# Layer 0 of a fused two-layer kernel: the residual is added by VectorE as one sum behind the third activation block, and TensorE's products of the rows with the identity are left out

## The chip, the cores and the metric

One core of one Trainium2 chip runs the whole program in one launch. The metric is device microseconds, the median of the timed executions; a profile of one further execution shows what each engine did. The engines are named as the profile names them: PE is TensorE's matmul side and PEld its weight load, DVE is VectorE, ACT is ScalarE, POOL is GpSimd, SP is SyncE.

## The reference, cut to what matters

```python
x = L0_attn_hidden_states                      # (2, 1024, 256), fp32
xn = _layernorm(x, axis=-1)
x = x + _L0_attn_ref(xn, ...) + _L0_ffn_ref(xn, ...)
xn = _layernorm(x, axis=-1)
x = x + _L1_attn_ref(xn, ...) + _L1_ffn_ref(xn, ...)
return x

# _L0_attn_ref: a memory read per head, then    out = combined @ Wo.T
# _L0_ffn_ref:  ff_gate = qdot(x, w_gating[0]); ff1 = qdot(x, w_gating[1])
#               outputs = qdot(gelu(ff_gate) * ff1, w_linear)        # fp8 operands
```

The line that the change concerns is the first sum: the residual x, the attention output of layer 0 and the feed-forward output of layer 0 are added, and the next layer norm works on the result.

## The kernel before, in words

The 2 x 1024 rows are worked in four stages n = 0 to 3, each of 512 rows (a chunk) as four tiles of 128 rows by 256 columns. A stage is layer 0 and then layer 1 for its chunk. The chunk's rows live in the tile `xg`, which holds x, then the sum of layer 0, then the sum of layer 1. In the trace the stages' layer 0 parts end near 95, 291, 566 and 752 us.

Each engine has its own instruction stream, written out by hand and in order; the streams meet at semaphores. `S["name"]` counts up once for each finished step, and `wait_ge` holds the engine's stream at that place. So what stands behind a waiting instruction waits too.

Layer 0 of a stage, as far as it matters here. The feed-forward part is worked in four blocks q = 0 to 3 of 256 hidden columns. For each, PE multiplies (`ffn0(q)`, L1374), ACT copies both halves out of PSUM and squares one (L581, L582, L586), DVE forms the inner polynomial (`gelu_inner`, L898 to L901), ACT takes the tanh (L593), and DVE finishes the activation (`gelu_outer`, L914, two times L919, L922), whose last instruction writes the block in fp8 and counts up `act8_ready`. When block q is there, PE multiplies it by the second feed-forward weight (L1444) into PSUM banks 4 and 5. The two row halves g = 0 and g = 1 have a bank each: PE first goes through all four blocks for g = 0, then through all four for g = 1 without a wait. Each finished half is copied by ACT to the bf16 tile `fb` (L618).

The attention part of layer 0 ends in `combT`, copied out of PSUM banks 6 and 7 by ACT. Then PE forms the attention output in banks 6 and 7. Before the change it first multiplies the four tiles of `xg` by the identity (L1427), so that the residual is in the banks already, and then adds the products with `wo0` (L1430), and counts up `y1_ready`. DVE's `add_feed_forward(g)` then sums the PSUM bank and `fb` into `xg` (L969), takes the statistics of the layer norm (L975, L978, L981), POOL forms the reciprocal root (L392), DVE normalises (L793), and PE transposes (L1304), which begins layer 1.

In stages 1 to 3 PE also works off the output projection of the previous stage's layer 1 inside layer 0: `output(i)` is 12 matmuls (L1294, L1295, L1296 with `GH`, `GL`), and `output(4, 5)` stands behind the attention output, `output(6)` ahead of block 3's product for g = 0. DVE adds these results to the other chunk's rows with L848. In stage 0 there is no previous stage; instead PE, ACT, DVE and POOL prepare weights (`prep(...)`: L1265 and L1276 on PE, L811 and L819 on DVE, L421 on POOL), and two of PE's weight products wait for DVE's L819, which stands behind the last activation block. Behind all of it PE issues a few dummy matmuls (`stay_awake`, L1327).

Of the kernel before, what the change touches and what calls it, by code (L numbers as in the profile page):

```python
# [11 lines left out]
NC = T // CH  # L12
TPC = CH // 128
KD = D // 128
# [23 lines left out]
def fused_two_layers(nc, x_in, const_in, wq0_in, wo0_in, mem_in, mnorm_in, mrow_in, bw_in, bwself_in,  # L38
# [3 lines left out]
    ALU, ACT, AX = mybir.AluOpType, mybir.ActivationFunctionType, mybir.AxisListType  # L42

    ctx = ExitStack()
    with ctx:
# [164 lines left out]
        def token_major(bank, t):  # L210

            return ps[:, bank + t // 2, (t % 2) * 256:(t % 2) * 256 + D]

        def token_major_all(bank):
            return ps[:, bank:bank + 2, :].rearrange("p b (t d) -> p (b t) d", t=2)
# [21 lines left out]
        link = sem("dve_link")  # L237
        names = """var_ready rstd_ready xn_ready xT_ready xnT_ready xq8_ready xsplit_ready q_ready e_ready sig_ready
        gu_ready gate_copied up_copied sq_ready inner_ready tanh_ready act8_ready norm_ready r_ready rbc_ready sn_ready comb_done
        combT_ready y0_ready y1_ready fb_ready ra_ready th_ready kvc_ready kvs_ready kss_ready knr_ready ktok_ready  # L240
        kT_ready kth_ready ktl_ready xaw_ready xawT_ready zh_ready zl_ready m_ready tt_ready hf_ready hh_ready hs_ready
        z_ready zw_ready z2T_ready z2h_ready z2l_ready y2_ready y2_added
        qp_ready qn_ready qc_ready qr_ready qrope_parts qt_ready qth_ready qtl_ready
# [509 lines left out]
        def _(dve):  # L753
# [11 lines left out]
            def linked(ins):  # L765

                k_link[0] += 1
                ins.then_inc(link, 1)
                dve.wait_ge(link, k_link[0])
# [82 lines left out]
            def layer0(n, prev):  # L852
# [104 lines left out]
                gelu_inner(3)  # L957
                prep(WD + 2)
                gelu_outer(2)
                gelu_outer(3)  # L960
                if prev is None:
                    query_weights_low(0)
                    query_weights_low(1)
                dve.wait_ge(S["y1_ready"], n + 1)

                def add_feed_forward(g):
                    dve.wait_ge(S["fb_ready"], 2 * n + g + 1)
                    ts = slice(2 * g, 2 * g + 2)
                    linked(v.tensor_tensor(xg[:, c, ts], token_major_all(6)[:, ts], fb[:, ts], ALU.add))  # L969

                for g in range(2):
                    add_feed_forward(g)
# [272 lines left out]
        def _(pe):  # L1245
# [84 lines left out]
            def layer0(n, prev):  # L1330
# [93 lines left out]
                prep(WD, WD + 1)  # L1424
                pe.wait_ge(S["combT_ready"], n + 1)
                for t in range(TPC):
                    mm(token_major(6, t), ident, xg[:, n % NC, t, :], start=t % 2 == 0, stop=False)  # L1427
                for t in range(TPC):
                    for k in range(KD):
                        last = mm(token_major(6, t), combT[:, k, t * 128:t * 128 + 128], wo0[:, k, :],  # L1430
                                  start=False, stop=k == KD - 1 and t % 2 == 1)
                last.then_inc(S["y1_ready"], 1)
                prep(WD + 2, WQ)
                output(4, 5)
# [423 lines left out]
```

## Time and profile before

| | |
|---|---|
| time before, median of 3 runs | 989.21 us (986.32 to 990.12) |
| the profiled execution's own time | 994.3 us |
| its span, first to last instruction | 992.5 us |
| mean granted clock of TensorE over the span | 0.982 of full speed |
| PE busy | 924.0 us (93%) |
| DVE busy | 766.3 us (77%) |
| ACT busy | 559.7 us (56%) |
| POOL busy | 291.8 us (29%) |

The median is the number that counts. The profiled execution was 5.1 us longer than the median, so a sum made in its trace is carried over as a ratio. Busy time of PE is modelled, since matmuls are pipelined: two consecutive matmuls overlap in the rows, and what one of them costs is the distance from start to start.

### The profile page before, as it was taken

To read this page: it belongs to the slowest core of one execution; us is meant where nothing else is said; L and a number is where in the kernel's file an instruction comes from. 1 tells how busy PE (TensorE), PEld (TensorE's weight loads), DVE (VectorE), ACT (ScalarE), POOL (GpSimd) and SP (SyncE) were. 2 spreads that over 40 slices of the span, in tenths; PEclk is the share of its full clock that TensorE was granted. 3 is DMA by queue.
4 is the path that set the end of the run, shared out by engine and by line. 5 is a ranking of instruction groups with operands and counts; after the bars stand their busy time and mean duration, and the time that the engine had idled before them with its cause. 6 is when DMAs were issued, how large, how long until landed. Compare 5 with 4: busy or idle time off the path is not lost.

```text
span 992.5 us, 24418 instructions
## 1 busy us (share of the span) xinstructions
PE 924.0 (93%) x8883; PEld 617.8 (62%) x9001; DVE 766.3 (77%) x1638; ACT 559.7 (56%) x1122; POOL 291.8 (29%) x376
## 2 busy tenths in 40 slices
PE   4797899999999989999999999999899998999998
PEld 2356466776575656666665746677665655666666
DVE  3766757887787679998977776788778578999993
ACT  1352335777433458787873434677632356878783
POOL 1421018554000652222220005755101172222221
PEclk9697999999999999999999999999999999999999
DMA  9404000000010000000000000000000000000000
GB/s 332 171 0 149 1 2 1 3 0 1 1 41 4 1 2 1 1 0 0 0 2 1 22 22 1 2 1 0 1 1 23 1 1 2 1 0 0 0 1 22
DMA packets 12581, 20.18 MB, mean 20 GB/s; under 512 B 1708, under 2 KB 10908, under 8 KB 12004
## 3 DMA queue, kind: packets, MB, share of 16 engines
q1 hardware_dynamic: 11716, 17.84, 5.2%
q10 hardware_dynamic: 800, 1.45, 0.4%
q8 instruction: 44, 0.72, 0.3%
q14 instruction: 21, 0.17, 0.1%
HBM read 17.19 MB, written 2.10 MB: 19 GB/s over the span
## 4 chain that ended last, share of the span: by engine, by line
PE 74%; DVE 13%; ACT 5%; issue 4%; POOL 1%; DMA 1%; DVEq 0%; ACTq 0%; POOLq 0%
PE ps L1295 6%; PE ps L1296 6%; PE ps L1651 6%; PE ps L1294 6%; PE ps L1652 5%; PE ps L1630 5%; PE ps L1650 5%; PE ps L1669 4%; PE ps L1687 3%; PE ps L1686 3%; PE ps L1688 3%; PE ps L1594 3%; PE ps L1406 2%; PE ps L1374 2%; PE ps L1360 2%
## 5 line engine op out<-in xcount | busy, mean ns | idle before, releaser
L701 ACT ACTIVATE arena<-ps 128x512 bf16<-128x512 f32 (+1 forms) x352 | 183.3, 521 | 94.1 <-PE ps L1669 71.1
L1154 DVE TENSOR_TENSOR arena<-ps,arena 128x512 bf16<-128x512 f32 (+1 forms) x352 | 204.4, 589 | 26.7 <-ACT ps L702 24.9
L1140 DVE TENSOR_REDUCE pm<-ps 128x1 f32<-128x512 f32 (+3 forms) x384 | 206.0, 550 | 24.4 <-PE ps L1630 11.0
L702 ACT ACTIVATE ps<-ps 128x512 f32<-128x512 f32 (+1 forms) x352 | 182.8, 519 | 0.0
L1686 PE MATMUL ps<-LAT,arena 128*128 128x65 bf16 x1152 | 141.6, 193 | 3.2 <-DVE arena L1154 2.4
L1687 PE MATMUL ps<-LAT,arena 128*128 128x64 bf16 x1152 | 142.3, 195 | 0.0
L1688 PE MATMUL ps<-LAT,arena 128*128 128x65 bf16 x1152 | 140.7, 191 | 0.0
L1651 PE MATMUL ps<-arena,KTH 128*128 (+4 forms) x384 | 125.0, 326 | 1.9
L1652 PE MATMUL ps<-arena,KTL 128*128 (+4 forms) x384 | 123.4, 326 | 0.0
L1686 PEld LDWEIGHTS ps<-LAT,arena 128*128 128x128 bf16 x1152 | 109.0, 96 | 17.7 <-DVE arena L1154 3.8
L1687 PEld LDWEIGHTS ps<-LAT,arena 128*128 128x128 bf16 x1152 | 107.9, 97 | 17.7
L1630 PE MATMUL ps<-KTH,arena 128*128 128x512 bf16 (+3 forms) x332 | 104.5, 317 | 10.3 <-DVE pm L1140 8.8
L1650 PE MATMUL ps<-arena,KTH 128*128 (+3 forms) x348 | 111.3, 320 | 0.1
L1688 PEld LDWEIGHTS ps<-LAT,arena 128*128 128x128 bf16 x1152 | 108.8, 99 | 0.0
L1669 PE MATMUL ps<-maxd,onesb 128*128 128x512 bf16 (+3 forms) x318 | 101.8, 320 | 1.1 <-POOL maxd L453 1.1
L474 POOL TENSOR_TENSOR arena<-arena,linv 128x256 f32<-128x256 f32 x64 | 39.2, 613 | 171.7 <-DVE linv L1159 170.3
L495 POOL TENSOR_TENSOR arena<-arena,const 128x256 f32<-128x256 f32 x64 | 46.5, 727 | 131.2 <-ACT arena L668 130.5
L668 ACT COPY arena<-ps 128x512 f32<-128x512 f32 x64 | 37.5, 585 | 59.8 <-PE ps L1296 59.8
L453 POOL TENSOR_TENSOR maxd<-identb,nm 128x512 bf16<-128x512 bf16 x32 | 33.3, 1039 | 98.7 <-DVE nm L1147 62.4
L392 POOL TENSOR_TENSOR rstd<-ve,nhalf 128x2 f32<-128x2 f32 x16 | 11.6, 734 | 157.1 <-DVE ve L981 150.4
L1633 PE MATMUL ps<-maskb,identb 128*128 128x128 bf16 x256 | 55.9, 218 | 1.3
L1652 PEld LDWEIGHTS ps<-arena,KTL 128*128 128x128 bf16 x384 | 37.5, 98 | 26.4
(261 smaller groups left out, 2171.2 us busy)
## 6 DMA issues: line engine op xcount, KB each, us to landing
xg<-x_dram SPq DMA_DIRECT2D x4, 512.0 KB, 4.0
arena<-wg_dram SPq DMA_DIRECT2D x1, 2048.0 KB, 13.4
arena<-wqT_dram SPq DMA_DIRECT2D x1, 2048.0 KB, 10.7
arena<-wo_dram SPq DMA_DIRECT2D x1, 2048.0 KB, 9.3
out_dram<-xg SPq DMA_DIRECT2D x4, 512.0 KB, 3.0
arena<-wgu_dram SPq DMA_DIRECT2D x1, 1376.0 KB, 13.5
const<-const_dram ACTq DMA_DIRECT2D x1, 1088.0 KB, 12.7
arena<-wl_dram SPq DMA_DIRECT2D x1, 1024.0 KB, 16.6
```

Of the source, the lines that this page charges most:

```text
L701: nc.scalar.activation(PH[:, p, cols], s, ACT.Exp)
L702: nc.scalar.activation(s, s, ACT.Exp).then_inc(S["ph_ready"], 1)
L1140: v.tensor_reduce(pm[:, par, at:at + 1], ps[:, bank, 0:w], AX.X, ALU.max, negate=True) \
L1154: v.tensor_tensor(PL[:, p, cols], ps[:, score_bank(c, u), cols], PH[:, p, cols], ALU.subtract) \
L1630: last = mm(ps[:, bank, 0:w], query(QTH, h, t, t + 1), KTH[:, half * 512:half * 512 + w], start=True, stop=half < c)
L1650: mm(dst, KTH[:, key], qh, start=k == 0, stop=False)
L1651: mm(dst, KTH[:, key], ql, start=False, stop=False)
L1652: mm(dst, KTL[:, key], qh, start=False, stop=False)
L1669: last = mm(ps[:, score_bank(c, u), at:at + (TPC - t0) * 128], onesb[:, :], maxd[:, par, t0:TPC, :].rearrange("p t c -> p (t c)"), start=F ...
L1686: mm(dst[:, 0:65], PH[:, p, tok], LAT[:, j, 0:65], start=u == 0 and t == 0, stop=False)
L1687: mm(dst[:, 0:64], PH[:, p, tok], LAT[:, j, 65:129], start=False, stop=False)
L1688: last = mm(dst[:, 0:65], PL[:, p, tok], LAT[:, j, 0:65], start=False, stop=u == NU - 1 and t == TPC - 1)
```

## The change

On PE the four matmuls of each stage with the identity (L1427) go, and the products with `wo0` now open the accumulation. On DVE one sum of the whole chunk, `xg = xg + PSUM banks 6 and 7`, stands between the third and the fourth activation block, behind a wait for `y1_ready`, with a new semaphore `y1_added`. The two later sums now add `fb` to `xg` and read no PSUM. The line numbers of DVE's code below the new sum move by two.

```diff
@@ VectorE, layer0
                 gelu_inner(3)
                 prep(WD + 2)
                 gelu_outer(2)
+                dve.wait_ge(S["y1_ready"], n + 1)
+                v.tensor_tensor(xg[:, c], xg[:, c], token_major_all(6), ALU.add).then_inc(S["y1_added"], 1)
                 gelu_outer(3)
                 if prev is None:
                     query_weights_low(0)
                     query_weights_low(1)
-                dve.wait_ge(S["y1_ready"], n + 1)
+                dve.wait_ge(S["y1_added"], n + 1)
 
                 def add_feed_forward(g):
                     dve.wait_ge(S["fb_ready"], 2 * n + g + 1)
                     ts = slice(2 * g, 2 * g + 2)
-                    linked(v.tensor_tensor(xg[:, c, ts], token_major_all(6)[:, ts], fb[:, ts], ALU.add))
+                    linked(v.tensor_tensor(xg[:, c, ts], xg[:, c, ts], fb[:, ts], ALU.add))
@@ TensorE, layer0
                 pe.wait_ge(S["combT_ready"], n + 1)
                 for t in range(TPC):
-                    mm(token_major(6, t), ident, xg[:, n % NC, t, :], start=t % 2 == 0, stop=False)
-                for t in range(TPC):
                     for k in range(KD):
                         last = mm(token_major(6, t), combT[:, k, t * 128:t * 128 + 128], wo0[:, k, :],
-                                  start=False, stop=k == KD - 1 and t % 2 == 1)
+                                  start=k == 0 and t % 2 == 0, stop=k == KD - 1 and t % 2 == 1)
                 last.then_inc(S["y1_ready"], 1)
```

In stage 1 DVE's stream stands as follows before the change, from the third activation block (its L914) to the first sum; `xg` are the chunk's rows, `ps` is PSUM, and the tiles of the activation are cut from `arena`.

```order
L914 TENSOR_SCALAR arena<-arena 128x1024 [waits tanh_ready]
L919 TENSOR_TENSOR arena<-arena 128x1024 [waits dve_link] x2
L922 TENSOR_SCALAR arena<-arena 128x1024 [waits dve_link]
L914 TENSOR_SCALAR arena<-arena 128x1024 [waits tanh_ready]
L919 TENSOR_TENSOR arena<-arena 128x1024 [waits dve_link] x2
L922 TENSOR_SCALAR arena<-arena 128x1024 [waits dve_link]
L969 TENSOR_TENSOR xg<-ps,arena 128x512 [waits fb_ready,y1_ready]
```

After the change the same place reads:

```order
L914 TENSOR_SCALAR arena<-arena 128x1024 [waits tanh_ready]
L919 TENSOR_TENSOR arena<-arena 128x1024 [waits dve_link] x2
L922 TENSOR_SCALAR arena<-arena 128x1024 [waits dve_link]
L961 TENSOR_TENSOR xg<-xg,ps 128x1024 [waits y1_ready]
L914 TENSOR_SCALAR arena<-arena 128x1024 [waits tanh_ready]
L919 TENSOR_TENSOR arena<-arena 128x1024 [waits dve_link] x2
L922 TENSOR_SCALAR arena<-arena 128x1024 [waits dve_link]
L971 TENSOR_TENSOR xg<-xg,arena 128x512 [waits fb_ready,y1_added]
```

The new sum stands ahead of the four instructions of the fourth activation block, and the wait for `y1_ready` has moved up with it.

On PE, stage 1, the place where the attention output is formed reads before the change:

```order
L1374 MATMUL ps<-arena,wg 128x512 x7
L1427 MATMUL ps<-xg,const 128x256 [waits combT_ready]
L1427 MATMUL ps<-xg,const 128x256 x3
L1430 MATMUL ps<-wo,arena 128x256 x8
L1294 MATMUL ps<-GH,arena 128x256 [waits out_added]
```

and after it:

```order
L1376 MATMUL ps<-arena,wg 128x512 x7
L1430 MATMUL ps<-wo,arena 128x256 [waits combT_ready]
L1430 MATMUL ps<-wo,arena 128x256 x7
L1296 MATMUL ps<-GH,arena 128x256 [waits out_added]
```

Four matmuls are gone, the wait for `combT_ready` has passed to the first product with `wo0`, and nothing else has changed its place.

## Rows read from the trace of the kernel before

**Rows 1.** The page: busy time of the engines, and the chain that ended last.
```profile
PE 924.0 (93%) x8883; PEld 617.8 (62%) x9001; DVE 766.3 (77%) x1638; ACT 559.7 (56%) x1122; POOL 291.8 (29%) x376
PE 74%; DVE 13%; ACT 5%; issue 4%; POOL 1%; DMA 1%; DVEq 0%; ACTq 0%; POOLq 0%
```

**Rows 2.** Timeline of PE in stage 3: start, us, engine, line, operation, count, idle before.
```profile
732.23 1.90 PE L1374 MATMUL ps<-arena,wg 128*128 128x512 fp8e4 x8 [0.30 <-ACT arena L582]
734.09 1.99 PE L1427 MATMUL ps<-xg,const 128*128 128x256 f32 x8
735.92 3.62 PE L1430 MATMUL ps<-wo,arena 128*128 128x256 f32 x16
739.37 0.27 PE L1294 MATMUL ps<-GH,arena 128*128 128x256 bf16 x1
...
741.99 1.47 PE L1444 MATMUL ps<-wl,arena 128*128 128x256 fp8e4 x12
743.30 0.27 PE L1294 MATMUL ps<-GH,arena 128*128 128x256 bf16 x1
...
744.61 2.35 PE L1444 MATMUL ps<-wl,arena 128*128 128x256 fp8e4 x20
```

**Rows 3.** Timeline of PE in stages 1 and 2, the same two places.
```profile
273.74 1.99 PE L1427 MATMUL ps<-xg,const 128*128 128x256 f32 x8
...
284.27 2.35 PE L1444 MATMUL ps<-wl,arena 128*128 128x256 fp8e4 x20
...
549.30 1.99 PE L1427 MATMUL ps<-xg,const 128*128 128x256 f32 x8
...
559.83 2.35 PE L1444 MATMUL ps<-wl,arena 128*128 128x256 fp8e4 x20
```

**Rows 4.** Timeline of DVE in stage 3.
```profile
739.34 0.42 DVE L914 TENSOR_SCALAR arena<-arena 128x1024 bf16<-128x1024 bf16 x1
...
741.25 0.69 DVE L922 TENSOR_SCALAR arena<-arena 128x1024 fp8e4<-128x1024 bf16 x1
741.86 0.42 DVE L914 TENSOR_SCALAR arena<-arena 128x1024 bf16<-128x1024 bf16 x1
742.31 1.42 DVE L919 TENSOR_TENSOR arena<-arena 128x1024 bf16<-128x1024 bf16 x2
743.76 0.69 DVE L922 TENSOR_SCALAR arena<-arena 128x1024 fp8e4<-128x1024 bf16 x1
745.94 0.69 DVE L969 TENSOR_TENSOR xg<-ps,arena 128x512 f32<-128x512 f32 x1 [1.48 <-ACT arena L618]
...
748.14 0.68 DVE L969 TENSOR_TENSOR xg<-ps,arena 128x512 f32<-128x512 f32 x1
```

**Rows 5.** Timeline of ACT in stage 3, its two copies of the feed-forward halves.
```profile
745.25 0.58 ACT L618 CAST arena<-ps 128x512 bf16<-128x512 f32 x1 [4.73 <-PE ps L1444]
747.00 0.58 ACT L618 CAST arena<-ps 128x512 bf16<-128x512 f32 x1 [1.16 <-PE ps L1444]
```

**Rows 6.** One line of DVE: L1097, layer 1's sum of chunk and PSUM.
```profile
L1097 DVE TENSOR_TENSOR xg<-xg,ps x4: 1220/1221/1222, 142.2 to 787.2; 128x1024 f32<-128x1024 f32 x4
```

**Rows 7.** Timeline of DVE and POOL in stage 0, around the third activation block.
```profile
75.62 1.04 DVE L922 TENSOR_SCALAR arena<-arena 128x1024 fp8e4<-128x1024 bf16 x1
76.59 0.89 DVE L914 TENSOR_SCALAR arena<-arena 128x1024 bf16<-128x1024 bf16 x1
77.51 1.42 DVE L919 TENSOR_TENSOR arena<-arena 128x1024 bf16<-128x1024 bf16 x2
...
75.44 1.74 POOL L421 TENSOR_TENSOR WDL<-arena,WDH 128x256 bf16<-128x256 f32 x2 [3.31 <-ACT WDH L545]
```

**Rows 8.** Timeline of PE in stage 0: the product that waits for DVE, and the last block products.
```profile
80.31 3.55 PE L1276 MATMUL ps<-arena 128*128 128x64 f32 x16 [2.44 <-DVE WQL L819]
...
87.81 3.33 PE L1444 MATMUL ps<-wl,arena 128*128 128x256 fp8e4 x16
```

**Rows 9.** Windows: us, busy and count of PE, PEld, DVE, ACT, POOL, then PEclk, DMA share, GB/s.
```profile
77.00:80.40 3.40, 0.96 (x9) 0.65 (x8) 3.30 (x6) 0.60 (x1) 0.19 (x1) 1.00 0.02 5
80.40:83.80 3.40, 3.40 (x17) 3.40 (x18) 0.45 (x1) 0.00 (x0) 0.00 (x0) 0.51 0.86 278
356.10:359.50 3.40, 1.51 (x12) 0.85 (x10) 1.37 (x3) 0.58 (x1) 2.51 (x4) 1.00 0.01 2
```

**Rows 10.** Timeline of POOL's short powers and of DVE beside them.
```profile
747.98 0.71 POOL L392 TENSOR_TENSOR rstd<-ve,nhalf 128x2 f32<-128x2 f32 x1 [43.33 <-DVE ve L981]
...
299.76 1.11 POOL L431 TENSOR_TENSOR arena<-arena,nhalf 128x4 f32<-128x4 f32 x1 [9.14 <-DVE arena L1039]
...
299.93 0.28 DVE L1042 TENSOR_TENSOR arena<-arena,const 128x128 f32<-128x128 f32 x1
300.45 0.42 DVE L1044 TENSOR_TENSOR arena<-arena 128x256 f32<-128x256 f32 x1
```

More of the change, by code:

```diff
@@ L239, in fused_two_layers @@
         gu_ready gate_copied up_copied sq_ready inner_ready tanh_ready act8_ready norm_ready r_ready rbc_ready sn_ready comb_done
-        combT_ready y0_ready y1_ready fb_ready ra_ready th_ready kvc_ready kvs_ready kss_ready knr_ready ktok_ready
+        combT_ready y0_ready y1_ready y1_added fb_ready ra_ready th_ready kvc_ready kvs_ready kss_ready knr_ready ktok_ready
         kT_ready kth_ready ktl_ready xaw_ready xawT_ready zh_ready zl_ready m_ready tt_ready hf_ready hh_ready hs_ready
```

## The prediction

> **What bounds the kernel now.** I read the page first. PE is busy 93% of the span and holds 74% of the chain that ended last, DVE 77% and 13% [rows 1]. A reader could stop there and subtract matmuls. That average covers mostly the attention of layer 1, and the change lies elsewhere, so the next view is the timeline of layer 0, engine by engine, in the stretch between the last feed-forward product of the first kind (L1374) and the first sum (L969). From the start of L1427 to block 3's L1444 are 10.53 us in stages 1 and 2 and 10.52 in stage 3 [rows 2, 3], so one stage stands for three; I work with stage 3.
>
> PE runs through that stretch without a gap: L1427 starts at 734.09, L1430 at 735.92, output(4, 5) at 739.37, the products of blocks 0 to 2 at 741.99, output(6) at 743.30 and block 3's product at 744.61 [rows 2]. DVE runs without a gap too: the third activation block starts at 739.34, its L922 at 741.25, the fourth block starts at 741.86 and its L922 ends at 743.76 + 0.69 = 744.45 [rows 4]. So block 3's product on PE, at 744.61, begins 0.16 us after DVE has delivered what it multiplies. Of this a weight load of about 0.1 us has to come first (PE's matmuls of this kind are spaced by 1.31 / 12 = 0.11 us, from 741.99 to 743.30 [rows 2]). The two engines arrive at the same moment, and either of them being late would make block 3's product late. Behind it DVE is idle for 1.48 us, until ACT has copied the first half out of PSUM [rows 4, 5].
>
> Where DVE's third and fourth blocks come from decides whether DVE can get earlier. They hang on ACT's copies of L1374's result and on the tanh, all of which stand ahead of, or beside, the matmuls that the change removes. So DVE gets nothing from an earlier PE here.
>
> **The change part by part.**
>
> What it removes: four fp32 matmuls per stage, 8 passes in the trace. From the start of L1427 to the start of L1430 are 735.92 - 734.09 = 1.83 us [rows 2], 7.3 us in four stages. L1430 with its wait takes 739.37 - 735.92 = 3.45 us, so after the change it begins at 734.09 and output(4, 5) at 737.54. That sequence takes 741.99 - 739.37 = 2.62 us, so the products of blocks 0 and 1 begin at 740.16 and end at 741.03. Block 2 needs the third activation, which ends at 741.25 + 0.69 = 741.94 [rows 4], and DVE's place for that isn't moved. PE stands 0.9 us. Block 2's product then ends near 742.5, output(6) near 743.8, and PE is at block 3's product 0.8 us earlier than before. The remaining 1.0 us went into the wait for block 2. Even without any new sum, DVE's fourth block (744.45) would hold PE there. The removal is therefore worth nothing at this point: the engine that gets faster arrives at a wait whose end doesn't move.
>
> What it adds: one DVE sum of 128x1024 fp32, from SBUF and PSUM to SBUF. The same operation with the same shapes is L1097 in layer 1: 1.221 us, and 1.220 to 1.222 in four cases [rows 6]. Consecutive DVE instructions that don't depend on each other overlap by 0.08 us (L922 at 741.25 lasts 0.69, L914 starts at 741.86 [rows 4]), so the sum moves the fourth block by 1.221 - 0.08 = 1.14 us. Its own wait is over: y1_ready comes at about 737.9 after the change, and the sum would start at 741.86.
>
> What is queued behind it: the four instructions of the fourth block. Their L922 now ends at 744.45 + 1.14 = 745.59. PE waits for it with a weight load and the matmul behind, so block 3's product starts near 745.73 instead of 744.61: 1.12 us later. From there the chain has no reserve. Block 3's product, ACT's copy (745.25), L969 (745.94), statistics, L969 of the second half (748.14), POOL's power and the normalisation follow each other directly. The second ACT copy, which ends at 747.58, has 0.56 us in hand, and moves with the rest since its 16 matmuls stand behind block 3's product [rows 4, 5]. Layer 1 begins with what comes out of this, and its first matmuls wait for it. I take 1.1 us per stage, with 0.9 as the lower end (all of the 0.16 us counted as slack) and 1.2 as the upper. DVE's idle 1.48 us in front of L969 stay what they were: the new sum, which alone would fit into them, is placed ahead of the work that everyone waits for.
>
> The two later sums read xg instead of PSUM. The size is the same, 128x512, and the trace has such sums with both inputs in SBUF at 0.28 us for 128 and 0.42 us for 256 columns [rows 10], a straight line that gives 0.70 for 512, against 0.69 now [rows 4]. I take 0. A price between -0.1 and +0.1 us over the four stages isn't excluded.
>
> Stage 0 differs, since POOL works there. DVE's L922 of the third block takes 1.04 us instead of 0.69, and the L914 behind it 0.89 instead of 0.42, while POOL's L421 runs until 75.44 + 1.74 = 77.18 [rows 4, 7]. After the change the new sum stands at 76.59. DVE sums with a PSUM input don't show such a stretching anywhere (L1097's four cases lie within 0.002 us [rows 6]), so I take 1.14 us for it. The L914 behind it then begins at 77.73, when POOL has ended, and L919 follows after 0.45 us instead of 0.92. The fourth block is late by 1.14 - 0.47 = 0.67 us. If the stretching passes to the new sum, it is 1.14 or more. PE waits 2.44 us for DVE's L819 behind that block [rows 8], so the delay goes to the chain in full. PE idles longer there, and it is already at half clock in these products: the granted clock is 1.00 while PE is 0.96 of 3.40 us busy, and 0.51 in the next stretch [rows 9]. A longer pause can't lower it further, but can shift when it comes back. I take 0.7 us, between 0 and 2.
>
> Sum: 0.7 + 3 x 1.1 = 4.0 us, from 0 + 3 x 0.9 = 2.7 to 2 + 3 x 1.2 = 5.6. The profiled execution would go from 994.3 to 998.3 us, a span of 996.5. The ratio 1.0040 on the median of 989.21 gives **993.2 us**. About 0.5% (4.9 us) is what a measurement of this kernel can tell from no change, so the likeliest outcome is a small loss that may be read as "the same".
>
> **A rule that is weighed against the trace.** POOL's power L392 of the first half runs from 747.98 to 748.69, and DVE's second sum begins inside it, at 748.14 [rows 4, 10]. Before, that sum had one SBUF input. Now it has two. Elsewhere, DVE's L1042 and L1044 have two SBUF inputs and run inside POOL's L431, a power of the same kind, and they take 0.28 and 0.42 us, with no stretching [rows 10]. Charging nothing therefore follows from the rows. The Trainium skill (SBUF — State Buffer, the section Who interferes with whom) says that a tensor_tensor with both inputs in SBUF contends with a GpSimd operation that reads SBUF, and that the one which comes second blocks fully. By that rule the second sum would end late by what is left of POOL's operation. The stretched bf16 operations of stage 0 fit the rule; the two rows beside L431 don't.
>
> **The rivals.**
>
> *PE bounds this stretch after all, faster.* What speaks for it is the 93% of the page and a chain that lies on PE through L1427 and L1430. What speaks against it is DVE's end at 744.45. It needs DVE's fourth block to end at least 1.8 us before PE wants it, and it decides if the sum hides and PE's gain passes through: 4 x 1.83 = 7.3 us less, ratio 0.9927, 982.0 us. Chance 0.06.
>
> *The sum is hidden or given back, about no change.* For this something independent of the chain would have to take up the delay, such as a different clock in stage 0. Between -1.5 and +2.5 us, 989.7 us. Chance 0.13.
>
> *The second sum waits for POOL.* 748.69 - 748.14 = 0.55 us in each of four stages, 2.2 us on top of 4.0: ratio 1.0062, 995.4 us. Chance 0.10.
>
> *The clock falls in stages 1 to 3.* PE now stands 0.9 us before block 2 and then 745.73 - 743.8 = 1.9 us before block 3. At half clock 16 matmuls of L1444 take 3.33 us [rows 8] against 2.35 for 20 at full clock [rows 2]. That and the first matmuls of layer 1 would cost some 3 us a stage, 9 us in three, on top of 4.0: 1002 us. Against it: with 1.51 of 3.40 us busy the clock stayed at 1.00 at 356 us [rows 9], and the new stretch from 742.3 to 745.7 holds 1.5 us of work. Chance 0.06.
>
> **How the numbers follow.** The main case has 0.65, with a range of its own from 991 to 995.5 us. The whole range has to hold 8 in 10. I leave out the case of the clock, that of PE as the bound and the rims, and with the spread of the three runs before (3.8 us) it goes from 988.5 to 997.5. Slower by over 0.5% means above 994.2, which lies not quite halfway from the likeliest time to the main case's upper end: I give it 0.14 of that case's 0.65. The POOL case adds 0.09, the clock 0.06 and the rims 0.02, together 0.31. Faster by over 0.5%: 0.06. The rest, 0.63, is the same.
>
> **What would show it right or wrong.** In the profile after, stages 1 to 3 should show PE with two new idle times, near 0.9 us before block 2's L1444, released by DVE's L922, and near 1.9 us before block 3's. DVE should be without a gap from L898 of the fourth block to its L922, the new L961 at 1.22 us in between, and 1.5 us idle before the first L971 as before. L971 should take 0.69 us. From the start of L1430 to the first L971 should pass 745.94 + 1.1 - 734.09 = 12.9 us, against 745.94 - 734.09 = 11.8 from the start of L1427 now. In stage 0 the fourth block's L914 should be back to about 0.42 us. I am wrong if L961 starts late (then y1_ready is its bound), if PE has no wait before block 3, if L971 is over 0.8 us, or if the granted clock in the three stages leaves 1.00.

## The result, and the profile after

| | median | lowest to highest | executions |
|---|---|---|---|
| before | 988.12 us | 985.76 to 995.35 | 20 |
| after | 996.73 us | 990.33 to 1002.64 | 20 |

The ratio is 1.0076, 95% interval 1.0056 to 1.0097: slower, by 7.5 us where 4.0 were forecast, and inside the stated range, 0.8 us from its upper end. The ratios given here are estimates over all executions of a comparison, not quotients of the two medians (that would be 1.0087 here). The spread is part of the result. The fastest executions lie 4.6 us apart (990.33 - 985.76), near the forecast; the medians lie 8.6 us apart.

The page of the changed kernel, busy times and the chain:

```profile
PE 923.0 (93%) x8969; PEld 610.4 (62%) x8969; DVE 769.3 (78%) x1642; ACT 560.1 (56%) x1122; POOL 292.4 (29%) x376
PE 71%; DVE 16%; ACT 5%; issue 4%; POOL 1%; DMA 1%; DVEq 0%; ACTq 0%; POOLq 0%
```

DVE's share of the chain went from 13% to 16% and PE's from 74% to 71% [rows 1]. The span of this execution is 991.9 us against 992.5 before, which looks like no loss. It isn't comparable as it stands: the third activation block of stage 0 begins at 67.89 us here and at 73.73 before. The kernel before was profiled in an execution whose TensorE stayed at half clock from 33 to 53 us, the changed one from 32 to 42, in a part of the program that both share. In stages 1 to 3 the clock is full in layer 0, so distances there can be compared; in stage 0 they can be only where no matmul is on the way.

PE's timeline in stage 3, the same places as [rows 2]:

```profile
730.55 1.90 PE L1376 MATMUL ps<-arena,wg 128*128 128x512 fp8e4 x8 [0.30 <-ACT arena L582]
732.41 3.72 PE L1430 MATMUL ps<-wo,arena 128*128 128x256 f32 x16
738.59 1.04 PE L1444 MATMUL ps<-wl,arena 128*128 128x256 fp8e4 x8
740.32 0.61 PE L1444 MATMUL ps<-wl,arena 128*128 128x256 fp8e4 x4 [0.69 <-DVE arena L922]
743.96 2.36 PE L1444 MATMUL ps<-wl,arena 128*128 128x256 fp8e4 x20 [1.73 <-DVE arena L922]
```

DVE's, the same places as [rows 4]:

```profile
737.66 0.42 DVE L914 TENSOR_SCALAR arena<-arena 128x1024 bf16<-128x1024 bf16 x1
...
739.57 0.69 DVE L922 TENSOR_SCALAR arena<-arena 128x1024 fp8e4<-128x1024 bf16 x1
740.17 1.21 DVE L961 TENSOR_TENSOR xg<-xg,ps 128x1024 f32<-128x1024 f32 x1
741.30 0.42 DVE L914 TENSOR_SCALAR arena<-arena 128x1024 bf16<-128x1024 bf16 x1
...
743.21 0.69 DVE L922 TENSOR_SCALAR arena<-arena 128x1024 fp8e4<-128x1024 bf16 x1
745.30 0.69 DVE L971 TENSOR_TENSOR xg<-xg,arena 128x512 f32<-128x512 f32 x1 [1.39 <-ACT arena L618]
...
747.50 0.68 DVE L971 TENSOR_TENSOR xg<-xg,arena 128x512 f32<-128x512 f32 x1
```

Read the two side by side. PE has lost its 1.83 us of identity products and shows two waits, 0.69 and 1.73 us, both ended by DVE's L922. DVE is without a gap from the third block to the last L922, with the sum of 1.21 us in it, and then idle for 1.39 us. From the first matmul behind L1376 to the last block's L1444 are 743.96 - 732.41 = 11.55 us, against 10.52 before [rows 2]: 1.03 us longer, and 11.55 and 11.56 us in stages 1 and 2.

POOL's power of the first half stands beside DVE's second sum:

```profile
747.34 0.71 POOL L392 TENSOR_TENSOR rstd<-ve,nhalf 128x2 f32<-128x2 f32 x1 [44.36 <-DVE ve L983]
```

It runs until 748.05; the sum that begins at 747.50 takes 0.68 us, as it did with one SBUF input. In stage 0, DVE's third and fourth block, and POOL beside them:

```profile
69.78 1.04 DVE L922 TENSOR_SCALAR arena<-arena 128x1024 fp8e4<-128x1024 bf16 x1
70.74 1.21 DVE L961 TENSOR_TENSOR xg<-xg,ps 128x1024 f32<-128x1024 f32 x1
71.88 0.41 DVE L914 TENSOR_SCALAR arena<-arena 128x1024 bf16<-128x1024 bf16 x1
...
74.38 1.28 DVE L819 SCALAR_TENSOR_TENSOR WQL<-ps,WQH 128x512 bf16<-128x512 f32 x2
...
69.61 1.75 POOL L421 TENSOR_TENSOR WDL<-arena,WDH 128x256 bf16<-128x256 f32 x2 [3.31 <-ACT WDH L545]
```

The new sum isn't stretched, although POOL's L421 runs until 71.36 beside it, and the L914 behind it is back at 0.41 us. From the third block's L914 (67.89) to L819 are 6.49 us; before they were 79.57 - 73.73 = 5.84. The delay there is 0.65 us.

So the mechanism stands in the trace. What it gives for the whole kernel is about 4 us. The other 3 to 4 us of the ratio are not in these places. The windows of the profile lead to one further place, in layer 1 of stage 1 (busy time of PE, PEld, DVE, ACT, POOL, then the granted clock):

```profile
352.00:356.00 4.00, 2.23 (x13) 1.27 (x13) 1.94 (x5) 1.22 (x3) 2.36 (x3) 1.00 0.03 6
356.00:360.00 4.00, 3.57 (x11) 1.46 (x12) 1.86 (x4) 1.67 (x3) 2.42 (x4) 0.57 0.00 0
282.00:290.00 8.00, 6.86 (x53) 5.17 (x51) 7.19 (x22) 1.89 (x4) 1.50 (x2) 1.00 0.08 29
744.00:752.00 8.00, 6.86 (x52) 5.04 (x53) 6.16 (x20) 1.92 (x4) 1.50 (x2) 1.00 0.00 1
```

TensorE is at half clock (1.2 of 2.4 GHz) for most of 356 to 360 us, behind a stretch in which it was 2.2 of 4 us busy. The profile before has no half-clock stretch from 101 us to the kernel's last microsecond. In layer 0 of stages 1 and 3, around the new waits, the clock is full.

What the fall at 356 us costs can be read from the same two traces. The distance from layer 1's first L1465 in stage 1 to the third block's L914 in stage 2 holds the place and ends ahead of the new sum. Before and after:

```profile
291.94 2.03 PE L1465 MATMUL ps<-ra,arena 128*128 128x136 f32 x16
554.56 0.42 DVE L914 TENSOR_SCALAR arena<-arena 128x1024 bf16<-128x1024 bf16 x1
...
288.58 2.03 PE L1465 MATMUL ps<-ra,arena 128*128 128x136 f32 x16
551.79 0.42 DVE L914 TENSOR_SCALAR arena<-arena 128x1024 bf16<-128x1024 bf16 x1
```

That is 262.62 us before and 263.21 after: 0.6 us. (The identity products lie in this distance too, but without them and without a fall it is the same 262.6 us, as the table behind the experiments shows.) This one execution, at 993.66 us, therefore doesn't show where the rest of the 7.5 us comes from; it needs others.

### The profile page after: what moved, and what is told of

It is laid out like the page before. It is cut to its first block, busy times and chain, and to the rows that moved or that the text cites. A ratio compares the mean times of both kernels' runs of the same rounds, so it can differ in the third digit from the quotient of the medians.

```text
span 991.9 us, 24476 instructions
## 1 busy us (share of the span) xinstructions
PE 923.0 (93%) x8969; PEld 610.4 (62%) x8969; DVE 769.3 (78%) x1642; ACT 560.1 (56%) x1122; POOL 292.4 (29%) x376
## 4 chain that ended last, share of the span: by engine, by line
PE 71%; DVE 16%; ACT 5%; issue 4%; POOL 1%; DMA 1%; DVEq 0%; ACTq 0%; POOLq 0%
PE ps L1630 6%; PE ps L1296 6%; PE ps L1298 5%; PE ps L1297 5%; PE ps L1650 5%; PE ps L1652 5%; PE ps L1651 5%; PE ps L1669 4%; PE ps L1687 3%; PE ps L1686 3%; PE ps L1688 3%; PE ps L1594 3%; PE ps L1376 2%; PE ps L1408 2%; PE ps L1362 2%
## 5 line engine op out<-in xcount | busy, mean ns | idle before, releaser
L1650 PE MATMUL ps<-arena,KTH 128*128 (+4 forms) x384 | 125.5, 327 | 0.1
L1651 PE MATMUL ps<-arena,KTH 128*128 (+4 forms) x384 | 125.3, 326 | 0.0
L1630 PE MATMUL ps<-KTH,arena 128*128 128x512 bf16 (+3 forms) x384 | 117.2, 326 | 8.0 <-DVE pm L1142 8.0
L474 POOL TENSOR_TENSOR arena<-arena,linv 128x256 f32<-128x256 f32 x64 | 39.3, 615 | 171.5 <-DVE linv L1161 169.4
L1652 PEld LDWEIGHTS ps<-arena,KTL 128*128 128x128 bf16 x384 | 37.6, 98 | 26.7 <-issue 0.6
## 6 DMA issues: line engine op xcount, KB each, us to landing
arena<-wo_dram SPq DMA_DIRECT2D x1, 2048.0 KB, 10.7
```

The costliest lines, as they stand in the source:

```text
L1630: last = mm(ps[:, bank, 0:w], query(QTH, h, t, t + 1), KTH[:, half * 512:half * 512 + w], start=True, stop=half < c)
L1650: mm(dst, KTH[:, key], qh, start=k == 0, stop=False)
L1651: mm(dst, KTH[:, key], ql, start=False, stop=False)
L1652: mm(dst, KTL[:, key], qh, start=False, stop=False)
```

## The experiments

Four theories were held against each other. **A**: the new sum makes the fourth block late, and the chain is longer by about 4 us, whatever the clock does. **B**: TensorE's new waits in layer 0 bring the clock down. **C**: the clock falls in layer 1, at a wait that was there before, and whether it falls depends on the moment at which the delayed program reaches the place. **Chance**: 20 executions against 20 happened to fall apart.

### 1. The changed kernel again

No edit.

> The changed kernel, unaltered, once more. Theory A (delay): the new sum makes the fourth activation block late by 1.13 us and TensorE's product of it by 1.03 us in stages 1 to 3, about 4 us in all, whatever the clock does. Theory B (clock on top): the two new waits of TensorE (0.7 and 1.7 us a stage) let the granted clock fall in more executions, and this adds 3 to 4 us to the median, so that the ratio to the kernel before is near 1.0076 and a run's time falls with its mean granted clock. The rival to B is chance: then the ratio comes back to 1.004. In the profile the distance from the start of L1430 to the L1444 of the last block is 11.55 us in stages 1 to 3 under both.

Measured: 992.98 us median, 990.03 to 1002.0, ratio 1.006 (1.003 to 1.009). This time the clock was at half twice behind stage 0:

```profile
353.00:357.00 4.00, 3.29 (x12) 1.08 (x11) 2.48 (x5) 1.67 (x3) 1.99 (x3) 0.58 0.00 0
357.00:361.00 4.00, 3.82 (x24) 2.16 (x24) 2.89 (x6) 3.09 (x6) 0.00 (x0) 0.57 0.00 0
817.00:821.00 4.00, 3.02 (x12) 1.02 (x11) 2.55 (x5) 1.67 (x3) 1.04 (x1) 0.61 0.00 0
821.00:825.00 4.00, 3.78 (x23) 2.15 (x23) 2.89 (x6) 3.09 (x6) 0.00 (x0) 0.54 0.02 4
```

It is one place of the program in stages 1 and 3. PE's timeline in the kernel before shows what it is:

```profile
357.38 0.22 PE L1633 MATMUL ps<-maskb,identb 128*128 128x128 bf16 x1
359.49 0.66 PE L1594 MATMUL ps<-const,arena 128*128 128x128 f32 x4 [1.89 <-POOL arena L499]
...
362.14 0.39 PE L1630 MATMUL ps<-KTH,arena 128*128 128x512 bf16 x1 [1.14 <-DVE pm L1140]
```

PE waits 1.89 us for POOL's last rotated queries and, soon after, 1.14 us for a row maximum. I call it the weak place. It exists in both kernels. The two falls here, each 6.8 us at half clock, cost more than the one above: the distance in stage 1 is 264.1 us, 1.5 more than at full clock, and from the first L1465 of stage 3 to the end it is 1.7 us longer.

### 2. The sum behind the fourth block

```diff
                 gelu_outer(2)
-                dve.wait_ge(S["y1_ready"], n + 1)
-                v.tensor_tensor(xg[:, c], xg[:, c], token_major_all(6), ALU.add).then_inc(S["y1_added"], 1)
                 gelu_outer(3)
+                dve.wait_ge(S["y1_ready"], n + 1)
+                v.tensor_tensor(xg[:, c], xg[:, c], token_major_all(6), ALU.add).then_inc(S["y1_added"], 1)
```

> The sum stands behind the fourth activation block instead of the third. Theory A: it falls into the 1.39 us in which VectorE waits for ScalarE's copy, the last block's product starts 10.5 us after L1430 minus nothing, that is as early as in the kernel before (0 to 0.1 us later than there by the weight load), and the time is that of before, ratio 1.000, between 0.998 and 1.002. Theory B: TensorE still waits 0.7 us for the third block and about 0.7 for the last, so a part of the clock's loss stays: ratio 1.001 to 1.004. If the place of the sum did not matter, it would stay at 1.0076.

Measured: 990.07 us median, 986.49 to 995.46, ratio 1.0011 (0.9988 to 1.0034). The same instruction, behind the four of the fourth block instead of ahead of them, costs nothing that can be measured. DVE's timeline in stage 3:

```profile
735.20 0.42 DVE L914 TENSOR_SCALAR arena<-arena 128x1024 bf16<-128x1024 bf16 x1
...
739.62 0.69 DVE L922 TENSOR_SCALAR arena<-arena 128x1024 fp8e4<-128x1024 bf16 x1
740.23 1.21 DVE L962 TENSOR_TENSOR xg<-xg,ps 128x1024 f32<-128x1024 f32 x1
741.70 0.69 DVE L971 TENSOR_TENSOR xg<-xg,arena 128x512 f32<-128x512 f32 x1 [0.26 <-ACT arena L618]
```

The sum fills the pause in front of L971, and 0.26 us of the pause are left. From the third block's L914 to the first later sum are 6.50 us, against 6.60 before [rows 4] and 7.64 in the changed kernel. TensorE waits 0.70 and 0.59 us in this layer 0, so the waits alone, without the delay, are there too. In stage 0 there is no such gain: L819 stands directly behind the sum and comes 1.1 us later (74.79 - 67.82 = 6.97 us behind the third block's L914, against 5.84 before). That fits the lowest execution, 0.8 us above the lowest of before (985.71).

### 3. The products out, no sum

The residual is missing from the output of layer 0 here; the run is for its time alone.

```diff
-                dve.wait_ge(S["y1_ready"], n + 1)
-                v.tensor_tensor(xg[:, c], xg[:, c], token_major_all(6), ALU.add).then_inc(S["y1_added"], 1)
...
-                    linked(v.tensor_tensor(xg[:, c, ts], xg[:, c, ts], fb[:, ts], ALU.add))
+                    linked(v.tensor_tensor(xg[:, c, ts], token_major_all(6)[:, ts], fb[:, ts], ALU.add))
```

> Only the removal: the products with the identity are out and no sum takes their place, so the residual is left out of layer 0's output (its time is read for that part alone). Theory A: the removal is worth nothing, since VectorE's fourth block ends at the same moment: ratio 1.000, VectorE idle 1.4 to 1.5 us before its first sum. If TensorE bounded this stretch, it would be 4 x 1.83 = 7.3 us faster, 0.9927. Theory B: TensorE waits 0.7 us twice a stage and the ratio is above 1, up to 1.003.

Measured: 990.1 us median, 985.94 to 992.32, ratio 1.0004 (0.9983 to 1.0025). Taking 7.3 us of matmuls off TensorE gave nothing. In stage 3:

```profile
733.20 0.42 DVE L914 TENSOR_SCALAR arena<-arena 128x1024 bf16<-128x1024 bf16 x1
...
739.70 0.69 DVE L969 TENSOR_TENSOR xg<-ps,arena 128x512 f32<-128x512 f32 x1 [1.39 <-ACT arena L618]
```

DVE is idle 1.39 us ahead of its first sum, and the distance of experiment 2 is again 6.50 us. The removal shortens it by 0.1 us a stage, the slack that the prediction had left open.

### 4. The sum alone

```diff
                 gelu_outer(2)
+                dve.wait_ge(S["y1_ready"], n + 1)
+                v.tensor_tensor(xn, xg[:, c], token_major_all(6), ALU.add)
                 gelu_outer(3)
```

> Only the addition: the kernel before with its products, and one more VectorE sum of the same size (128x1024, from xg and PSUM) at the changed kernel's place, written to a tile that nothing reads. Theory A: it costs what the whole change costs there, TensorE's last product 1.03 us later in each of stages 1 to 3 and 0.7 us in stage 0, 4 us, ratio 1.004. Theory B: TensorE waits only before the last block (1 us), not before the third, so the clock falls less often than in the changed kernel, and the ratio stays at 1.004 while the changed kernel's is 1.0076. If B is wrong both are alike.

Measured: 994.27 us median, 990.58 to 1002.92, ratio 1.0051 (1.0029 to 1.0073). The products are still there and TensorE waits once, 0.87 us. The kernel behaves like the changed one all the same, up to executions at 1002.9. In stage 3:

```profile
745.25 0.42 DVE L914 TENSOR_SCALAR arena<-arena 128x1024 bf16<-128x1024 bf16 x1
...
747.77 1.21 DVE L961 TENSOR_TENSOR arena<-xg,ps 128x1024 f32<-128x1024 f32 x1
...
752.89 0.69 DVE L971 TENSOR_TENSOR xg<-ps,arena 128x512 f32<-128x512 f32 x1 [1.39 <-ACT arena L618]
```

The distance from the third block's L914 to the first later sum is 7.64 us, that of the changed kernel. The profiled execution was one of the long ones, with a span of 1001.1 us. Its clock was at half from 33 to 53 us, and at the weak place both times:

```profile
363.00:367.00 4.00, 2.95 (x11) 1.01 (x9) 2.70 (x5) 1.67 (x3) 1.78 (x3) 0.60 0.00 0
...
828.00:832.00 4.00, 3.05 (x10) 1.11 (x9) 2.78 (x5) 1.36 (x4) 0.57 (x1) 0.50 0.00 0
```

### 5. The new waits of layer 0 filled

```diff
                             if q == 3:
                                 output(6)
+                            if prev is not None and q >= 2:
+                                stay_awake(2, 3 if q == 2 else 7)
                             pe.wait_ge(S["act8_ready"], n * 4 + q + 1)
```

> The changed kernel with TensorE's two new waits of stages 1 to 3 filled with dummy matmuls (3 ahead of the third block's product, 7 ahead of the last one's, in a free bank), which fit into the 0.7 and 1.7 us. Theory B (idle TensorE in layer 0 brings the clock down): the executions near 997 and 1002 us go away and the ratio comes to 1.0043. Theory C (it is where the delayed program meets the clock's own timing at a weak place of layer 1, the 1.9 us wait for the last turned queries in stages 1 and 3): nothing changes, ratio 1.006 to 1.008, a third to a half of the executions at 996 or more.

Measured: 993.2 us median, 989.78 to 997.34, ratio 1.0044 (1.0021 to 1.0068). The ratio alone is what B asked for, and it misses the 1.006 to 1.008 that C gave; so does the share of executions at 996 us or more, 2 of 12. The profile says something else. The dummies do their work, since PE's waits in stage 3 are down to one of 0.22 us. The clock falls at the weak place nevertheless:

```profile
358.00:362.00 4.00, 2.99 (x10) 0.92 (x8) 2.77 (x5) 1.52 (x3) 1.44 (x2) 0.55 0.00 0
362.00:366.00 4.00, 3.78 (x31) 2.31 (x31) 3.15 (x6) 3.10 (x7) 0.00 (x0) 0.60 0.00 0
```

No execution of the 12 was above 1000 us, where 5 of the 44 of the changed kernel are (all its measurements). That is too few to count. In their mean clock the 12 are like the unfilled kernel (the table below), and that speaks against B.

### 6 and 7. The weak place of layer 1 filled, before and after

The same edit in both kernels; in stages 1 and 3 `c` is 1.

```diff
+                    if c and i == 17:
+                        stay_awake(6, 8)
                     if i >= 2:
                         turn(i - 2)
```

> The kernel before with 8 dummy matmuls in the 1.9 us wait of layer 1 in stages 1 and 3 (ahead of the turning of the last queries). Theory C: the clock stays full there, but the kernel before seldom lost it there, so the median moves by 0 to -0.5 us and only the rare execution at 995 goes: ratio 0.999 to 1.000. Theory B says the same of this kernel; if the dummies were in the way it would be slower by up to 0.5 us.

> The changed kernel with the same 8 dummies at the weak place of layer 1 and nothing filled in layer 0. Theory C: no execution is at 996 us or more, the range is about that of the kernel before (5 to 7 us wide), shifted by 4.3 us, and the ratio is 1.004 to 1.005. Theory B: the fill is in the wrong place and the ratio stays near 1.0076.

Measured: before with the fill 989.61 us median, 986.08 to 995.72, ratio 1.0003 (0.9977 to 1.0029); after with the fill 991.76 us, 989.63 to 998.61, ratio 1.0038 (1.0014 to 1.0062). PE's wait for POOL is down to 0.17 us in the changed kernel with the fill, and the clock is full across the place:

```profile
354.79 1.89 PE L1329 MATMUL ps<-onesb 128*128 128x512 bf16 x8
356.84 0.65 PE L1594 MATMUL ps<-const,arena 128*128 128x128 f32 x4 [0.17 <-POOL arena L499]
```

```profile
354.00:358.00 4.00, 3.83 (x22) 1.86 (x20) 0.83 (x3) 1.05 (x2) 3.65 (x5) 1.00 0.02 4
358.00:362.00 4.00, 2.86 (x26) 1.48 (x26) 3.20 (x7) 2.42 (x6) 1.13 (x2) 1.00 0.00 0
```

The changed kernel's profile has no half-clock stretch behind 99 us with the fill. Its ratio is that of the chain. But C's word that no execution would reach 996 us failed: two did, at 996.1 and 998.6, so another part of the spread lies elsewhere. The kernel before with the fill has two such executions as well.

### 8. The sum twice

```diff
                 dve.wait_ge(S["y1_ready"], n + 1)
+                v.tensor_tensor(xn, xg[:, c], token_major_all(6), ALU.add)
                 v.tensor_tensor(xg[:, c], xg[:, c], token_major_all(6), ALU.add).then_inc(S["y1_added"], 1)
```

> The changed kernel with a second sum of the same size beside the first, written to a tile that nothing reads, so the delay on VectorE is 2.3 us instead of 1.13 in each stage. The chain alone: another 1.14 us in each of four stages, 4.6 us more, lowest execution near 994.8. Theory B: TensorE idles still longer, and the executions 4 to 9 us above the lowest become more frequent, ratio 1.013 or more. Theory C: their share can go either way, since the place has moved on against the clock's timing; a ratio of 1.009 to 1.010 with a narrow range would speak for C alone.

Measured: 997.87 us median of 9, 994.22 to 1005.5, ratio 1.010 (1.0068 to 1.0131). The lowest execution is 4.2 us above the changed kernel's (990.01 in all its executions), against 4.6 foreseen. The surprise is the clock. In this profile it is full at the weak place in both stages, and half in layer 0 of stages 2 and 3, behind the wait, now 2.86 us long:

```profile
744.76 3.35 PE L1445 MATMUL ps<-wl,arena 128*128 128x256 fp8e4 x20 [2.86 <-DVE arena L922]
```

```profile
558.00:562.00 4.00, 4.00 (x24) 2.96 (x22) 2.80 (x8) 1.02 (x2) 0.71 (x1) 0.57 0.02 4
745.00:750.00 5.00, 5.00 (x33) 3.78 (x31) 3.39 (x10) 1.17 (x2) 0.71 (x1) 0.66 0.01 2
```

So a fall behind a wait of layer 0, as B has it, does occur where that wait is 2.9 us long; this wait wasn't filled in a run, so that it is the cause is argued. With the changed kernel's 1.7 us no profile shows it.

### 9. The changed kernel a third time

No edit; on one chip with the next two.

> The changed kernel once more, beside the next two on one chip. Ratio 1.006 to 1.0076, lowest execution near 990, about a third of them at 996 or more (theory C; the chain alone gives 1.0043).

Measured: 992.83 us median, 990.01 to 997.17, ratio 1.0042 (1.0021 to 1.0064). That is below the whole interval of the first comparison, and below what C gave (1.006 to 1.0076). Two of 12 executions lie at 996 us or more, where a third was expected. The clock was at half at the weak place of stage 1, from 356 to 360 us.

### 10. The sum behind the fourth block and the weak place filled

Edits of 2 and 6 together.

> The sum behind the fourth activation block, and the 8 dummy matmuls at the weak place of layer 1 in stages 1 and 3. The chain: the same length as in the kernel before, lowest execution 986 to 986.5; ratio 0.999 to 1.002. No half-clock stretch behind stage 0. It is the version that loses least while it keeps TensorE's products out; a gain over the kernel before is not expected, since VectorE's fourth block sets the end as before.

Measured: 988.14 us median, 986.18 to 993.11, ratio 0.9999 (0.9978 to 1.002). The changed kernel's whole loss is gone; there is no gain over the kernel before. No half-clock stretch from 95 us to the kernel's end (985 us).

### 11. Half the sum alone

```diff
+                dve.wait_ge(S["y1_ready"], n + 1)
+                v.tensor_tensor(xn[:, 0:2], xg[:, c, 0:2], token_major_all(6)[:, 0:2], ALU.add)
                 gelu_outer(3)
```

> The kernel before with its products, and a scratch sum of half the size (128x512) at the changed kernel's place. The chain: 0.61 us more on VectorE, of which 0.1 us is slack on TensorE: 0.5 us in each of stages 1 to 3 and about 0.1 in stage 0, where the stretched instruction behind it gets its 0.47 us back: 1.6 us, lowest execution near 987.5, ratio 1.0017. Theory C: the share of executions 6 us or more above the lowest lies somewhere between that of the kernel before and that of the changed one, or outside of both; a share in step with the delay would be no evidence for C over B.

Measured: 991.36 us median, 988.78 to 993.57, ratio 1.0015 (0.9996 to 1.0034). None of 12 lies 6 us above the lowest, yet the profile has the half-clock stretch at the weak place of stage 1, 356 to 360 us. The lowest execution is 3.5 us above that of the kernel before, where 2.2 were foreseen. The price rises with the sum's length, 1.0015, 1.0051, and for the double sum in the changed kernel 1.010.

### What the profiles and the clocks say together

Each profile is one execution, but the mean granted clock is on record for every execution. TensorE has two levels here, so a mean clock of 0.988 over 988.2 us means 2 x 0.012 x 988.2 = 24 us at half clock. The table has the half-clock stretches of each profile behind stage 0 (from 110 us to 980), the distance from L1465 in stage 1 to L914 in stage 2, and for all executions of the run the mean time at half clock and how many had a mean clock of 0.990 or more.

| kernel | delay of the chain in each of stages 1 to 3, us | weak place filled | half clock at | L1465 to L914, us | mean half clock, us | at 0.990 or more |
|---|---|---|---|---|---|---|
| before | 0 | no | none | 262.6 | 26.3 | 36 of 96 |
| 2, sum behind the fourth block | 0 | no | none | 262.6 | 30.2 | 2 of 12 |
| 3, products out | 0 | no | none | 262.6 | 29.5 | 1 of 12 |
| 11, half the sum | 0.5 | no | 356 | 263.2 | 29.8 | 0 of 12 |
| after | 1.0 | no | 356 | 263.2 | 39.3 | 0 of 20 |
| 1, after again | 1.0 | no | 353, 817 | 264.1 | 37.1 | 0 of 12 |
| 9, after, third time | 1.0 | no | 356 | 263.3 | 30.9 | 0 of 12 |
| 4, sum alone | 1.0 | no | 363, 828 | 264.4 | 35.8 | 0 of 12 |
| 5, layer 0 filled | 1.0 | no | 358 | 264.3 | 33.2 | 0 of 12 |
| 8, sum twice | 2.3 | no | 558, 745 (layer 0) | 262.6 | 36.8 | 0 of 9 |
| 6, before | 0 | yes | none | 262.6 | 26.7 | 2 of 12 |
| 7, after | 1.0 | yes | none | 262.6 | 27.4 | 2 of 12 |
| 10, sum behind | 0 | yes | none | 262.6 | 25.7 | 4 of 12 |

Not one of the 89 executions of a kernel with a delay and an unfilled weak place reached 0.990, and 11 of the 60 of the others did, beside the 36 of the kernel before. Filling the weak place brought the changed kernel from 31 to 39 us at half clock to 27.4, near the 26.3 of the kernel before; filling layer 0 left it at 33.2. The mean time alone is a blunt measure: experiments 2 and 3, without a delay, are at 30, about where 9 and 11 are.

The start of the program varies more than all of this. The third block's L914 of stage 0 begins at 64.5 to 65.1 us in the profiles with 3.4 us at half clock ahead of it and at 73.7 in the one of before, with 20.5. Both kernels share this part, and it moves an execution by up to 9 us.

## Why the prediction was right, and what its sum left out

**The removal is worth nothing: right.** Experiment 3 took the products out and nothing else, and moved the time by a ratio of 1.0004. PE's wait before the third block is 0.69 us where 0.9 was foreseen, and 1.73 before the fourth where 1.9 was.

**The sum costs its length on VectorE, in front of the work that everyone waits for: right.** It takes 1.21 us (1.22 foreseen), and PE's last product comes 1.03 us later in stages 1 to 3 (1.12 foreseen, 1.1 taken). The 0.16 us between DVE's end and PE's start held 0.1 us of slack, as experiment 3 shows. Experiment 4 has the delay without the removal. Experiment 2 moves the sum by four instructions, and the delay goes. This settles A for stages 1 to 3. The distance from the start of L1430 to the first L971 is 745.30 - 732.41 = 12.89 us, the 12.9 that the prediction named as its sign.

**Stage 0: right in place and size.** The delay is 0.65 us at L819 (0.67 foreseen). Further on the clock mixes in. At L1465, the first matmuls of layer 1, there are 93.29 - 67.89 = 25.40 us after and 98.06 - 73.73 = 24.33 before, 1.07 more, but TensorE was at half clock for 13.7 us of this stretch after and for 10.7 before. Profiles of like clock give less: experiment 3, also with 13.7 us, has 24.75, so 0.65; the two kernels with the weak place filled, with 10.9 and 11.2 us, differ by 0.4. With 3 x 1.03 the chain's delay is 3.5 to 3.8 us, where the sum said 4.0. The range for the clock in stage 0, 0 to 2 us, wasn't needed for this. The charge of 1.14 us for the new sum beside POOL was argued from four L1097 rows that show no stretching, yet no POOL instruction ran beside any of the four, so they couldn't show it. It held: 1.21 us, with L421 beside it. That part was luck.

The lowest executions of three comparisons lie further apart than the chain says: 990.33 - 985.76, 990.03 - 985.71 and 990.01 - 985.31 us, 4.3 to 4.7. They aren't of like clock, 0.988 against 0.990. With the weak place filled in both kernels the lowest are 989.63 and 986.08, 3.55 apart.

**The rival of POOL: wrong.** The second sum, with two SBUF inputs, ran beside POOL's power at 0.68 us. The rows beside L431 had said so. The stretched rows of stage 0 that the prediction set against them, L922 and L914, are tensor_scalar operations. A tensor_tensor with two SBUF inputs is stretched there too, DVE's L898 beside POOL's L421, against the same line in stage 3 with POOL idle:

```profile
63.80 1.15 DVE L898 TENSOR_TENSOR arena<-arena 128x1024 bf16<-128x1024 bf16 x1
...
735.41 0.69 DVE L898 TENSOR_TENSOR arena<-arena 128x1024 bf16<-128x1024 bf16 x1 [1.58 <-ACT arena L586]
```

So what the runs deny is a wait for a power on 128x2 or 128x4 elements, and no more.

**The term that was left out: the clock in layer 1.** The sum held no charge for the clock in stages 1 to 3, and the rival that did placed it in layer 0, behind the new waits, at 3 us a stage, and gave it 0.06. One of the prediction's own signs of being wrong, that the granted clock in the three stages leaves 1.00, did come: not where it was looked for, but in layer 1. In layer 0 of the changed kernel's stages 1 to 3 the clock stays full. It falls at the weak place of layer 1, which the profile before showed with 1.51 of 3.40 us busy at full clock [rows 9], and which I had used as evidence that such a stretch is harmless. It was harmless in that execution, and so it was in the profiles of experiments 2, 3 and 8. All six profiles of kernels with a delay of 0.5 to 1.0 us and the place unfilled have half clock there, none of the three with no delay has it, and the three filled ones don't. Filling the new waits of layer 0 didn't take it away, filling the place did, in the profiles and in the mean clock of all executions. That supports C against B for this kernel: the wait isn't longer than before (1.90 us, 1.89 before), it comes at another moment. What sets that moment wasn't measured.

How large this term is depends on the comparison. Read from the profiles, a fall of 3.4 us at the weak place costs 0.6 to 0.7 us, one of 6.8 us costs 1.5 to 1.8, and there are two such places: at most 3.5 us. An estimate for the three comparisons: the changed kernel spent 13.0, 10.5 and 3.9 us more at half clock than the kernel before (for the first, whose executions of before have no clock on record here, against the 26.3 of the 96). At 1.7 us for 6.8, as if all of it lay at the weak place, that is 3.2, 2.6 and 1.0 us, and with 3.5 to 3.8 of chain about 6.8, 6.2 and 4.6 us. Measured were ratios of 1.0076, 1.006 and 1.0042, or 7.5, 5.9 and 4.2 us. The same estimate is about 1 us too high for experiments 4 and 5. The place of the half-clock time is known only for the profiled executions, so the split is an estimate and no measurement.

Of the changed kernel's 44 executions 18 lay at 996 us or more, and the mean clock of 23 was at 0.981 or less. Of the 96 executions of the kernel before on the three chips of the experiments, 15 lay 6 us above the lowest and 3 had a clock of 0.981 or less. The share is higher in the changed kernel, and it varies: 11 of 20, 5 of 12, 2 of 12. So a part of the first ratio was chance too.

**What was luck.** The direction and the chain's size were earned. That 996.73 us lies inside the range wasn't: the range had left out the case of the clock, and about half of the 7.5 us lay outside the chain, most of it in the clock by the estimate above. The prediction also gave the loss of over 0.5% that came a chance of 0.31 and no visible change 0.63.

**What stays open.** Two executions of experiment 7 lay at 996.1 and 998.6 us although the weak place was filled, at a mean clock of 0.983 that a third one had at 993.3, so something other than the clock lengthens single executions too. Executions near 1002 us were never profiled in the changed kernel itself; the one profiled at a span of 1001.1, in experiment 4, had a long half-clock stretch at the start and both falls in layer 1. The start alone put it 9 us behind the shortest one (73.9 against 64.5 us at the third block), the falls 3.5. Whether the share of long executions follows the delay's size can't be said: the half sum had its fall in the profile and no execution 6 us above its lowest.

## What to carry to other kernels

Before counting what a removed instruction saves, follow its engine to the next wait and ask whether the end of that wait moves; here TensorE was 93% busy and 7.3 us of its matmuls were worth nothing. An instruction added to the engine that is waited for belongs behind the work that is waited for, if that engine has a pause there: the same sum cost about 4 us ahead of the last block and, behind it, nothing in stages 1 to 3 and 1.1 us in stage 0, where there was no pause. And when a change shifts the chain, look at every thinly busy stretch of TensorE further on in more than one execution: a stretch that kept its clock in one profile is no proof that it keeps it after the shift.

## What the runs showed of the hardware

- A wait of 1.89 us followed by one of 1.14 us, with TensorE 1.5 of 3.4 us busy [rows 9], went by at full clock in the profiles of before and of experiments 2, 3 and 8, and led to 3.4 or 6.8 us at half clock in six others. This cost 0.6 to 0.7 or 1.5 to 1.8 us. In experiment 8, behind the 2.86 us wait in layer 0, the clock fell in stages 2 and 3 and not in stage 1.
- Executions of one kernel differ by up to 12 us, and the time goes with the mean granted clock: in the changed kernel 990.0 to 992.1 us at 0.988, 996.7 to 1002.6 at 0.974 to 0.976. It isn't the clock alone: the kernel before has 990.4 to 995.4 us at 0.983.
- A VectorE sum of fp32 from SBUF and PSUM isn't stretched beside a GpSimd operation that stretches bf16 operations of VectorE: 1.21 us at 70.74, while the L922 ahead of it took 1.04 us instead of 0.69.
- A VectorE sum with two SBUF inputs isn't delayed by GpSimd's power on 128x2 elements: 0.68 us, begun 0.16 us into it. Beside GpSimd's L421, on 128x256 elements, one with bf16 inputs took 1.15 us instead of 0.69.
